# Decoder transfers in two passes, mask rows and batch 1's rope on VectorE, stacks of batches 1 to 7 in four loads of all heads

### Which function is being tuned?

```python
def cond(x, w):                       # modulated linear layer
    styles = w @ (affine_w / 8).T + affine_b
    d = rsqrt(sum((weight * styles) ** 2) + 1e-8)
    return clip((x * styles) @ weight.T * d + bias, -256, 256)

def attn(x):
    q, k, v = heads(x @ Wq.T + bq), heads(x @ Wk.T + bk), heads(x @ Wv.T + bv)
    att = rope(q) @ rope(k).T / sqrt(8)
    y = softmax(where(causal, att, -inf)) @ v
    return merge(y) @ Wo.T + bo

def cond2(x, mu):                     # a 128x128 weight and a bias for each batch
    U = (mu @ W_dec + b_dec).reshape(8, 129, 30)
    param = U @ V
    return x @ param[:, :-1] + param[:, -1]

def ffn(x):                           # weights cut to mean |w| times sign(w)
    return gelu(x @ bw1.T + b1) @ bw2.T + b2

x = x + attn(cond(x, cond_512))
x = x + ffn(cond2(x, cond_512))
```

### What was edited?

1. The store of the decoded weights is issued by SyncE in stage 1 and the loads that turn them in stage 3, in place of all in stage 4.
2. Batches 1 to 7 have their stack loaded for all 16 heads at once, four loads of twice the bytes in place of eight, all counted on one semaphore; batch 0 keeps its two halves.
3. The mask rows of slot 2 are written by VectorE; the two copies of QS and KS of slot 0 that ScalarE's queue made (624 and 640 KB) are gone. The six row copies of VectorE are each placed alone.
4. GpSimd's cosine and split of batch 1 go to VectorE.
5. MATS is loaded by SyncE at the start; the FFN's weights and VDEC are loaded one at a time in stages 1 to 3 in place of all at the start of stage 1.
6. The order of work on TensorE and ScalarE is altered in the front and in the ticks: `modulate(2)` and `demodulate(1)` stand ahead of `part1(0)`; `modulate(s+4)` moves from tick 7 of stage s to tick 0, `take_v` from 7 to 9. On TensorE `decode(0)` to `decode(2)` come later in the front, `turn_max` stands at tick 11 in place of 10, `out_product` at 8 in place of 9. In the tail after stage 6 (left out below) the same calls come in another order on TensorE, with `scores` of batch 7 in closer pairs and the products of the FFN more closely alternated, and `take_heads` and `finish(0)` one place earlier.

```diff
@@ -227,11 +226,15 @@
         N_WB = 3
         STACKED = 4
 
+        def parts_of(b):
+
+            return 2 if b == 0 else 1
+
         def stack_value(b, half):
 
             n = 0
             for bb in range(b % SLOTS, b + 1, SLOTS):
-                n += 16 * (STACKED + (bb >= 2 and half == 0))
+                n += 16 * (STACKED * (half < parts_of(bb)) + (bb >= 2 and half == 0))
             return n
 
         def unit_of(n):
@@ -271,16 +275,14 @@
             def stack_rows(b):
                 s = b % SLOTS
                 sp.wait_ge(scratch[b % 2], 64 * (b // 2 + 1))
-                if s < 2:
-                    sp.wait_ge(rows_set, 2 * (s + 1))
-                else:
-                    sp.wait_ge(third_set, 32)
+                if b < SLOTS:
+                    sp.wait_ge(rows_set, 2 * (b + 1))
                 if b >= SLOTS:
                     sp.wait_ge(st_psum, 12 * (b - SLOTS + 1))
                 if b >= 2:
                     sp.dma_start(QS[s][MROW:MROW + 2, :, :], zeros2).then_inc(stack[s][0], 16)
-                for half in range(2):
-                    hs = slice(8 * half, 8 * half + 8)
+                for half in range(parts_of(b)):
+                    hs = slice(8 * half, 8 * half + 8) if parts_of(b) == 2 else slice(0, H)
                     q, k = (SCR[b % 2][i].rearrange("n (d h) t -> (n d) h t", d=D)[:, hs, :]
                             .rearrange("p h t -> p (h t)") for i in range(2))
                     Q, K = (S[s][:, hs, :].rearrange("p h t -> p (h t)") for S in (QS, KS))
@@ -297,10 +299,13 @@
                     sp.dma_start(QS[s][MROW + part:MROW + part + 1, 8 * half:8 * half + 8, :],
                                  NM[8 * part:8 * part + 8, half, :]).then_inc(m_rows[s][half], 16)
 
-            def turn_decoded():
+            def store_decoded():
 
                 sp.wait_ge(dec_sb, N_DEC)
                 sp.dma_start(SCRU, UDEC[:, :]).then_inc(dec_scratch, 16)
+
+            def turn_decoded():
+
                 sp.wait_ge(dec_scratch, 16)
                 for a in range(2):
                     sp.dma_start(UT[K // 2 * a:K // 2 * (a + 1), :, :],
@@ -316,7 +321,9 @@
                     place_max(s + 1, 0)
                 if 0 <= s + 3 < B:
                     store_parts(s + 3)
-                if s == B - 4:
+                if s == 1:
+                    store_decoded()
+                if s == 3:
                     turn_decoded()
             for p in range(LAST):
                 sp.wait_ge(out_ready, p + 1)
@@ -369,7 +376,7 @@
             def scores_for_max(b, n):
                 s = b % SLOTS
                 _, h0, nh, t = unit_of(n)
-                if n % 6 == 0:
+                if n % 6 == 0 and n // 6 < parts_of(b):
                     pe.wait_ge(stack[s][n // 6], stack_value(b, n // 6))
                 if n == 0:
                     pe.wait_ge(prep, 4)
@@ -518,8 +525,8 @@
                         pv(s - 1, 0, 0)
                     if tick == 4 and front:
                         qk_product(s + 3)
-                    if tick == 6 and tail:
-                        turn_heads(s - 1)
+                    if tick == 11:
+                        turn_max(s + 1, 0)
                     scores_for_max(s + 1, tick)
                     if tick == 0 and tail:
                         pv(s - 1, 0, 1)
@@ -531,12 +538,12 @@
                         y_product(s + 3)
                     if tick == 3 and tail:
                         turn_out(s - 1)
-                    if tick == 6 and front:
+                    if tick == 6 and tail:
+                        turn_heads(s - 1)
+                    if tick == 8 and tail:
+                        out_product(s - 1)
+                    if tick == 8 and front:
                         v_product(s + 3)
-                    if tick == 9 and tail:
-                        out_product(s - 1)
-                    if tick == 10:
-                        turn_max(s + 1, 0)
                     scores(s, tick)
 
             def o2_product(p):
@@ -650,16 +657,13 @@
 
         @block.scalar
         def _(act):
-            def copy_rows():
-                act.wait_ge(rows_set, 2)
-                act.dma_start(QS[2][MROW + 2:, :, :], QS[0][MROW + 2:, :, :]).then_inc(third_set, 16)
-                act.dma_start(KS[2][MROW:, :, :], KS[0][MROW:, :, :]).then_inc(third_set, 16)
-
-            def load_ffn():
-                act.dma_start(MATS[:, :], mats).then_inc(in_mats, 16)
-                act.dma_start(VDEC[:, :], vdec).then_inc(in_vdec, 16)
-                act.dma_start(W12[:, :, :], w12).then_inc(in_ffn, 16)
-                act.dma_start(W12N[:, :, :], w12n).then_inc(in_ffn, 16)
+            def load_ffn(n):
+                if n == 0:
+                    act.dma_start(W12[:, :, :], w12).then_inc(in_ffn, 16)
+                if n == 1:
+                    act.dma_start(W12N[:, :, :], w12n).then_inc(in_ffn, 16)
+                if n == 2:
+                    act.dma_start(VDEC[:, :], vdec).then_inc(in_vdec, 16)
 
             def modulate(b):
                 if b == 0:
@@ -774,49 +778,48 @@
             demodulate(0)
             modulate(1)
             take_qk(0)
-            copy_rows()
             demodulate(1)
+            modulate(2)
             part1(0)
-            modulate(2)
             take_qk(1)
+            demodulate(2)
+            modulate(3)
             take_v(0)
+            part1(1)
             take_decoded(0)
-            demodulate(2)
             take_v(1)
-            part1(1)
             take_decoded(1)
             take_qk(2)
+            take_v(2)
             take_decoded(2)
-            take_v(2)
             take_max(0, 0)
             place_first_max(0)
             take_decoded(3)
             part1(2)
-            modulate(3)
             for s in range(B - 1):
                 front, tail = s + 3 < B, s > 0
                 for tick in range(12):
+                    if tick == 0 and s + 4 < B:
+                        modulate(s + 4)
+                    if tick == 0 and s == 5:
+                        signs()
                     if tick == 0 and s == 6:
                         mean_magnitudes()
-                    if tick == 0 and s == 1:
-                        load_ffn()
                     if tick == 0:
                         take_max(s, 1)
                     if tick == 0 and tail:
                         take_out(s - 1)
                     if tick == 1 and front:
                         demodulate(s + 3)
-                    if tick == 3 and s == 5:
-                        signs()
                     if tick == 4 and front:
                         take_qk(s + 3)
                     if tick == 6 and tail:
                         take_heads(s - 1)
-                    if tick == 7 and front:
+                    if tick == 8 and 0 < s < 4:
+                        load_ffn(s - 1)
+                    if tick == 9 and front:
                         take_v(s + 3)
-                    if tick == 7 and s + 4 < B:
-                        modulate(s + 4)
-                    if tick == 10:
+                    if tick == 11:
                         take_max(s + 1, 0)
                     if tick == 11 and front:
                         part1(s + 3)
@@ -1036,19 +1039,25 @@
                 v.tensor_copy(BB[:, :], PWB[2][:, 0:B]).then_inc(wb_ready, 1)
 
 
+            set_rows(0, 0)
             clip(0)
-            set_rows(0)
-            cosine_first()
+            set_rows(0, 1)
+            set_rows(1, 0)
             rope_sine(0, 0)
             rope_sine(0, 1)
+            cosine(0)
             clip(1)
             rope_sum(0)
-            split_first()
+            set_rows(1, 1)
+            split(0)
             rope_sine(1, 0)
+            rope_sine(1, 1)
+            cosine(1)
             clip(2)
-            rope_sine(1, 1)
             rope_sum(1)
-            set_rows(1)
+            set_rows(2, 0)
+            split(1)
+            set_rows(2, 1)
             reduce_max(0, 0)
             reduce_max(0, 1)
             reduce_max(0, 2)
...
```

More of the change, by code:

```diff
@@ L162, in build @@
         root_set = sem("root_set")
-        third_set = sem("third_set")
         rows_set = sem("rows_set")
@@ L255, in _ @@
             sp.dma_start(X[:, 2 * L:], xT[:, 2 * L:]).then_inc(in_x, 16)
+            sp.dma_start(MATS[:, :], mats).then_inc(in_mats, 16)
             def store_parts(b):
@@ L260, in store_parts @@
                 if b >= 2:
-                    for half in range(2):
+                    for half in range(parts_of(b - 2)):
                         sp.wait_ge(stack[(b - 2) % SLOTS][half], stack_value(b - 2, half))
@@ L490, in _ @@
             y_product(1)
-            decode(0)
             v_product(0)
             qk_product(1)
+            decode(0)
             y_product(2)
             v_product(1)
+            qk_product(2)
             decode(1)
-            qk_product(2)
-            decode(2)
             scores_for_max(0, 0)
```

(70 more changed lines are left out.)

### What did one profiled run look like?

How to read it: one execution, slowest core, us unless ns; L and a number is a source line. 1 busy time by engine, 2 the same in 40 slices (tenths; PEclk the granted TensorE clock), 3 DMA queues, 4 the chain that set the end, 5 groups by cost and what they waited for, 6 DMA issues and landing times.

```text
span 173.0 us, 4167 instructions
## 1 busy us (share of the span) xinstructions
PE 146.1 (84%) x1587; PEld 106.7 (62%) x1590; DVE 110.1 (64%) x216; ACT 102.9 (59%) x213; POOL 59.6 (34%) x60
## 2 busy tenths in 40 slices
PE   1579807859979879999989998399999999999992
PEld 1336306448859748958959957378879766454471
DVE  0376765965939876966957958374964582627352
ACT  3243540077939847958949939368946686644600
POOL 7000399242971970773872872400000000000000
PEclk9999996987999999999999999969998799999999
DMA  4999748633858383813632834370000000000303
GB/s 93 236 356 204 177 130 176 146 72 97 179 143 269 112 156 101 166 46 89 148 100 72 164 72 102 85 136 3 6 2 5 3 4 0 0 0 3 118 10 115
DMA packets 14802, 17.71 MB, mean 102 GB/s; under 512 B 2166, under 2 KB 12006, under 8 KB 14612
## 3 DMA queue, kind: packets, MB, share of 16 engines
q1 hardware_dynamic: 14086, 14.82, 34.6%
q10 hardware_dynamic: 696, 2.62, 5.9%
HBM read 10.64 MB, written 5.37 MB: 93 GB/s over the span
## 4 chain that ended last, share of the span: by engine, by line
PE 36%; POOL 22%; issue 12%; DMA 11%; DVE 5%; ACT 5%; SPq 5%; ACTq 1%; POOLq 0%; DVEq 0%
PE PSM L582 6%; POOL RS L887 6%; PE PST L564 4%; POOL REST L901 4%; POOL PARTS L907 4%; PE POUT L440 3%; DMA QS<-NM 3%; DVE MX L989 3%; POOL RC L880 3%; POOL RP L895 3%; PE PIN L551 3%; ACT PARTS L696 3%; DMA parts<-PARTS 2%; POOL PARTS L904 2%; PE PSM L387 2%
## 5 line engine op out<-in xcount | busy, mean ns | idle before, releaser
L989 DVE TENSOR_REDUCE MX<-PSM 128x2 f32<-128x512 f32 (+1 forms) x96 | 61.4, 684 | 25.5 <-PE PSM L387 24.9
L711 ACT ACTIVATE PX<-PST 128x512 f32<-128x512 f32 x96 | 52.1, 593 | 9.9 <-PE PST L418 8.2
L387 PE MATMUL PSM<-KS,QS 128*128 128x128 bf16 x256 | 35.8, 229 | 7.0 <-DMA KS<-parts 6.7
L387 PEld LDWEIGHTS PSM<-KS,QS 128*128 128x128 bf16 x256 | 22.2, 102 | 10.4 <-DMA KS<-parts 8.1
L417 PE MATMUL PST<-QS,KS 128*128 128x128 bf16 x128 | 22.6, 229 | 4.8 <-DMA QS<-NM 4.8
L385 PE MATMUL PSM<-KS,QS 65*128 65x128 bf16 x128 | 22.7, 231 | 0.4 <-DVE MX L989 0.4
L418 PE MATMUL PST<-QS,KS 65*128 65x128 bf16 x128 | 22.6, 229 | 0.0
L440 PE MATMUL POUT<-PX,VA 128*32 128x256 f32 x256 | 20.1, 386 | 2.3 <-ACT PX L711 2.3
L880 POOL TENSOR_TENSOR RC<-QK,ROPE 128x512 f32<-128x512 f32 x7 | 9.4, 1336 | 32.7 <-ACT QK L689 32.7
L417 PEld LDWEIGHTS PST<-QS,KS 128*128 128x128 bf16 x128 | 12.9, 103 | 6.9 <-DMA QS<-NM 5.3
L737 ACT ACTIVATE NM<-PIN 16x256 bf16<-16x256 bf16 x16 | 5.8, 365 | 17.2 <-PE PIN L400 17.1
(11 more groups left out here) (109 smaller groups left out, 242.2 us busy)
## 6 DMA issues: line engine op xcount, KB each, us to landing
parts<-PARTS SPq DMA_DIRECT2D x32, 128.0 KB, 2.2
KS<-parts SPq DMA_DIRECT2D x16, 128.0 KB, 3.7
QS<-parts SPq DMA_DIRECT2D x16, 128.0 KB, 3.8
QS<-parts SPq DMA_DIRECT2D x16, 64.0 KB, 3.5
KS<-parts SPq DMA_DIRECT2D x16, 64.0 KB, 3.7
PX<-wdec SPq DMA_DIRECT2D x1, 967.5 KB, 8.0
X<-xT SPq DMA_DIRECT2D x1, 768.0 KB, 10.9
outT<-PX SPq DMA_DIRECT2D x3, 256.0 KB, 2.4
```

The lines of the kernel that those rows point to most:

```text
L387: m = mm(out[:, at:at + P], QS[s][:, h, q], KS[s][:, h, q], start=True, stop=True)
L711: nc.scalar.activation(PX[:, 6 * (b % 2) + u // 2, 512 * (u % 2):512 * (u % 2) + 512], PST[(12 * b + u) % 3][:, :], ACT.Exp, scale=float(D ...
L989: v.tensor_reduce(MX[:, b % 2, t, h0:h0 + nh], PSM[(12 * b + n) % 3][:, :].rearrange("p (h k) -> p h k", h=nh), AX.X, ALU.max) \
```

### How long did it take before?

| what | before |
|---|---|
| time, median of 3 (lowest to highest) | 174.82 us (174.2 to 175.29) |
| the profiled execution: its own time, its span | 174.84 us, 173.0 us |
| mean granted TensorE clock of the span | 0.961 |
| busy: PE, DVE, ACT, POOL | 146.1, 110.1, 102.9, 59.6 us |
| TensorE busy, 22 to 27 us | 0.13 us of 5.00 |
| TensorE busy and its granted clock, 27 to 34 us | 6.23 us of 7.00 at 0.76 |
| TensorE busy and its granted clock, 34 to 45 us | 8.93 us of 11.00 at 0.84 |
| TensorE busy, 57.4 to 108 us | 47.5 us of 50.6 |
| TensorE busy, 108 to 111.2 us | 0.07 us of 3.20 |
| TensorE busy, 111.2 to 151 us | 39.5 us of 39.8 |
| store of parts: KB, median us from issue to landing | 128 KB, 2.2 us |
| load of a stack's rows, 8 heads: KB, median us to landing | 64 or 128 KB, 3.5 to 3.8 us |

### What was predicted before the run?

It took batch 0's chain of transfers to bound the kernel before 27 us and TensorE from 57 us on. Sum: 174.8 - 3.1 (decoder) - 1.5 (start) - 0.9 (FFN weights) = 169.3 us, range 166.3 to 172.3.

### Faster or slower?

Run time went down by 3.8%.

The changed kernel takes 168.24 us (median of four, 168.01 to 169.62) against 175.06 us before, taken anew beside it: ratio 0.9624, 95% interval 0.9548 to 0.97. Its profiled execution took 168.01 us, with a span of 166.0 us at a mean granted clock of 0.969. Executions of either kernel spread by over 1% in this study, so ratios carry intervals of about one per cent on each side; executions over 1.5% above the fastest of their kernel are left out of the ratios, and where only one is left there is no ratio.

The account below looks back on a forecast made before the run.

Parts of the forecast that it names:

- the decoder's stop: From 105.16 us SyncE's queue waits for the decoder's store before sending the mask's maximum; TensorE waits 3.52 us; counted -3.1 us.
- the start: TensorE's 5.10 us before its first scores: -1.9 + 1.2 for parts, -0.8 for batch 0's stack; counted -1.5 us.
- the loads of the FFN's weights: The maximum's transfer at 53.47 us took 3.88 us beside 1.3 MB of weights, now spread over three stages; counted -0.9 us.
- the loads of all heads: Halving the issues for stacks saves SyncE 1.9 us a stage, but stacks arrive a stage ahead; counted nothing.
- slower case: 177 us: x and row copies hold batch 0's first part 3 us; TensorE waits 2 us more for stacks in two stages.
- the parts' landing: At the start, batch 0's third parts took 4.13 us to land, median of such stores 2.2; counted -1.9 us.
- The charge: At the start, batch 2's modulation stands ahead of batch 0's first part and waits for the load of x; +1.2 us.
- The faster stack: At the start, batch 0's stack loads in a quieter queue; counted -0.8 us.
- The third gain: FFN weights spread over three stages, so the maximum's transfer at 53.47 us no longer takes 3.88 us; counted -0.9 us.

### Why the prediction came out on the right side, and what it had wrong

The prediction was 169.3 us (166.3 to 172.3); 168.24 was measured against 175.06, ratio 0.9624. It summed three gains: the decoder's stop, the start, and the loads of the FFN's weights. The first two are confirmed, each larger than counted; the third is not shown, and the loads of all heads, counted at nothing, brought waits. That the sum came so near is in part luck: gains counted too small and waits left out partly cancel.

**The main cause is the decoder's stop.** The prediction said that TensorE stands while SyncE's queue waits for the decoder's store to land ahead of the mask's maximum, and counted -3.1 us. With only the store and the turned loads issued earlier and apart, the kernel before took 169.79 us, ratio 0.974, about 4.5 us less; with store and loads alone put back together, the changed kernel took 173.21 us, 3.9 us more by the ratios. The mechanism was right, the size too small. By its own times the whole wait of 3.52 us would go, and it counted 0.4 us less without a reason; and it left out that the stop is followed by slow work. Three traces have the stop (3.12 to 3.53 us of waiting): the kernel before, the same with only the mask rows given to VectorE, and the changed kernel with the decoder's transfers put back. In each, TensorE's next 3 us have a mean granted clock of 0.54 to 0.72 of 2.4 GHz, that is partly at 1.2 GHz, and the stage (from ScalarE's copy of batch 5's second maximum to that of batch 6's) takes 15.75 to 16.21 us at a mean of 0.89, where it takes 11.2 to 12.3 us at 1.00 in the five traces without it. The Trainium skill says under "TensorE: Matmul & The Clock Gate", section "HAM oscillation — how this bites in real kernels", that bursts of matmuls between waits for transfers start at the lower clock. The three traces agree that slow work follows the wait, but TensorE first ran 0.2 to 1.2 us at 1.00; and a wait of 1.54 us in the changed kernel, with TensorE busy throughout behind it, was followed by 1.00.

**The change gives part of that back.** The prediction said that stacks arrive a stage ahead and counted nothing for loading all heads at once. That step failed. Batch 7's loads went out from 104.54 us on, TensorE wanted the stack at 109.92, and it had landed at 111.4. The first scores now wait for the whole stack: at batch 1 TensorE waited 1.76 us for it (0.37 before), and at batches 3 to 7 0.88, 0.20, 0.15, 0.76 and 1.54 us, against one such wait, 1.22 us at batch 3, before. The last of these is why the stage of the stop shrank by 3.50 us (15.75 to 12.25) in the whole change and by 4.54 (to 11.21) with the decoder alone; it differs between executions, and in the trace of the changed kernel with the old order of the tail it was 0.55 us and the stage 11.26. Loading every stack in halves left one wait of 0.54 us and showed 3.0 us more of waits for the maxima; it took 167.09 us, ratio 0.9568 (0.9469 to 0.9667), not to be told from the changed kernel. So the waits are shown, and what they cost in time is not. The prediction's slower case (177 us, where its terms 169.3 + 3 + 4 give 176.3) had TensorE waiting 2 us more for stacks in two stages; waits of up to 1.76 us came, but the delay of batch 0's first part that it added did not.

**The start gained more than was counted.** The prediction saw the two transfers of mask rows, 1.26 MB, crowding batch 0's stores and loads. It counted -1.9 us for the parts' landing, -0.8 for a faster load of batch 0's stack, and +1.2 for the modulation of batch 2, which now waits for the large load of x ahead of batch 0's first part: -1.5 in all. In the traces the first scores begin 3.35 us earlier (23.52 in place of 26.87), and 2.4 us are left at the end of batch 0's second maximum, as the longer wait for batch 1's stack lies between. The parts landed in 1.80 us in place of 4.13, so that term was right and larger. The charge was wrong: the modulation began at 13.32 us in place of 15.36, and the first part ran at 13.73, earlier than the 14.14 of before. With the two transfers put back into the changed kernel the modulation began at 14.66, so about 1.3 of these 2.0 us are theirs. The faster stack was not seen either: from the parts' landing to the first scores it took 5.09 us in place of 4.60. With the rows alone given to VectorE the kernel before took 172.63 us, ratio 0.9859, its parts landed in 1.80 us, and its scores began at 23.80 us; so neither batch 1's move off GpSimd nor ScalarE's new order is needed for this. The Trainium skill says under "DMA: Bandwidth & Descriptors", section "Issuing engines are not separate DMA queues", that transfers started by different engines share the same DMA engines and interleave. The traces agree: beside the two transfers of ScalarE's queue the parts, on SyncE's queue, took 4.13 and 3.66 us, and without them 1.80.

The decoder's transfers alone gave 0.974 and the rows alone 0.9859; multiplied this is 0.9603, and the whole change has 0.9624. So no gain is seen for the rest of the change, but the three intervals leave room for some 2.7 us either way.

**The third gain isn't shown.** The prediction counted -0.9 for a maximum that travelled 3.88 us beside 1.3 MB of FFN weights. At the end of ScalarE's copy of batch 0's second maximum the changed kernel is 2.37 us ahead, and at that of batch 2's 2.44: what the stage of the loads gained (0.66), the stage before it lost (0.59). Over all eight traces these two stages together take 27.90 to 28.83 us in the three with the loads in one stage and 27.04 to 28.37 in the five with them spread. No run changed this alone.

**1.6 us in the comparison of the traces cannot be put down to the change.** The tail, from the copy of batch 6's second maximum to the end, takes 53.16 us in the kernel before and 51.56 in the changed one, and looks like a gain of its new order. It is one stretch at a granted 0.61 (131.9 to 136 us) in that one execution: with the old tail order put into the changed kernel it took 51.94 us, and in the two other kernels that keep the old tail, one of them with the stop, 52.03 and 52.00. Executions without a trace may have slow stretches too: over the span, the kernel before was granted 0.937 to 0.96 in the other executions that its later ratios rest on, and where they were slow is not known.

### What carries over to other kernels?

In a queue that issues in program order, a store, the wait for it and the load that depends on it belong far apart, in stages where their data are ready and nothing urgent stands behind them; look for the wait that holds an unrelated small transfer. A bulk copy of constants costs time where the critical chain is made of transfers, also if another engine's queue starts it (2.5 us of 175 here, by the ratio 0.9859); an engine that only waits there can write them instead. A load of all heads in one piece is fewer issues, but the first reader waits for all of it. A stop of TensorE should be priced with the stretch behind it, and a difference of clock between two single traces should be looked for in a third before it is put down to a change.

### What did the runs show of the hardware?

Three stops of 3.12 to 3.53 us were followed by 3 us at a mean granted clock of 0.54 to 0.72; over the stage TensorE was busy 1.3 to 1.7 us longer for the same count of instructions (12.04 and 12.12 against 10.71 us for 176, 12.63 against 10.97 for 181). The length of a wait alone does not tell what follows. Behind one of 1.54 us at 111.46 us in the changed kernel the clock stayed at 1.00; behind one of 1.76 us at 33.37 in the same trace, where TensorE had been busy in only 3.10 of the last 5.40 us, it was 0.59 in the next 4.00 us. The clock also fell once with TensorE busy all along: in the kernel before it was busy 4.10 of 4.10 us up to 131.9 us, with products of 30 rows in the last two, and then ran at 0.61 for 4.10 us. The same products stand in the tail of the seven other traces, where the clock stays at 1.00; what made it fall in that one execution stays open.

Beside 1.26 MB of copies on ScalarE's queue, the 128 KB stores of batch 0's third parts on SyncE's queue took 3.43 to 4.13 us to land in three traces; in the three traces without the copies whose chain shows them they took 1.80 us.
